# Attention of one transformer block: the head-half fold in three parts, a running minimum, and value products between the two turns of a step

### What is the reference?

```python
qkv = (layernorm(x, ln1_g, ln1_b).reshape(B, H * W, C) @ qkv_w + qkv_b)   # q, k, v
attn = jnp.einsum('bqc,bkc->bqk', q * scale, k)
attn = attn + rel_h[..., :, None] + rel_w[..., None, :]     # 2304 x 2304 of each head
attn = jax.nn.softmax(attn, axis=-1)
out = jnp.einsum('bqk,bkc->bqc', attn, v)
out = out @ proj_w + proj_b
x = shortcut + out                                          # then layer norm and MLP
```

### What was edited?

DVE's sum of the two halves becomes a copy of both by ACT, and POOL adds them. The fold moves to turn buffer 1 and is cut in three, one query tile in each of steps 4, 5 and 6, ahead of the second turn. The negated query scale turns the scores' sign, so that each score instruction takes its running minimum from the one before and the three reductions for the exponential's bias fall away. Within a step PE runs turn, product, turn, product in place of two turns and two products. DVE's lead wait for the turns goes. The diff leaves out the constants, the semaphores and the sign of the query bias.

```diff
@@ -425,7 +425,7 @@
                     wait(act, lo_done, t - 2)
                     col = 3 * u + oc
                     if u < 2:
-                        bias, scale = con["q_bias"][:, col:col + 1], SCALE
+                        bias, scale = con["q_bias"][:, col:col + 1], -SCALE
                     else:
                         bias, scale = con["qk_b"][:, col:col + 1], 1.0
                     act.activation(yq[oc][:, :], ps[oc][:, 0:CH], ACT.Identity, scale=scale,
@@ -647,20 +647,19 @@
         probs = [n_.sb(f"probs{i}", [P, TOK]) for i in range(6)]
         pT_hi = [n_.sb(f"pT_hi{i}", [P, CH], F32R) for i in range(6)]
         pT_lo = [n_.sb(f"pT_lo{i}", [P, CH], F32R) for i in range(6)]
-        mx = [n_.sb(f"max{i}", [P, 3]) for i in range(6)]
-        nmax = [n_.sb(f"negmax{i}", [P, 1]) for i in range(6)]
+        low = [n_.sb(f"low{i}", [P, 3]) for i in range(6)]
         sums = [n_.sb(f"sums{i}", [P, 3, 3]) for i in range(2)]
         total = [n_.sb(f"total{i}", [P, 3]) for i in range(2)]
         rinv = [n_.sb(f"rinv{i}", [P, 3]) for i in range(2)]
         oT = [n_.sb(f"oT{i}", [P, 2, CH]) for i in range(2)]
-        halves = n_.sb("halves", [P, 3, HD])
+        halves = n_.sb("halves", [P, 2, 3, HD])
         o = [n_.sb(f"o{i}", [P, 3, HD]) for i in range(2)]
         w_raw = n_.sb("pr_w_raw", [P, KC * C])
         score_ps = n_.ps("score_ps", [P, 2, 512])
         turn_ps = [n_.ps(f"turn_ps{i}", [P, 2, 512]) for i in range(2)]
         out_ps = n_.ps("out_ps", [P, 2, 512])
         WIDE = CH // 2
-        fold_ps = turn_ps[0][:, :, WIDE:2 * WIDE].rearrange("p r (t d) -> p r t d", d=HD)
+        fold_ps = turn_ps[1][:, :, WIDE:2 * WIDE].rearrange("p r (t d) -> p r t d", d=HD)
         turned_half = [turn_ps[i][:, :, 0:WIDE].rearrange("p r (t i) -> p r t i", i=HD) for i in range(2)]
         row_tiles = [slice(0, HD), slice(HD, P)]
 
@@ -769,18 +768,22 @@
             @block.gpsimd
             def _(pool):
                 def weigh(g, p):
-                    pool.wait_ge(summed, g - 1)
+                    pool.wait_ge(halved, g - 1)
                     pool.wait_ge(inverted, 2 * g - 2)
                     if not none(g - 4):
                         pool.wait_ge(o_out[p], 16 * ((g - 2) // 2))
-                    pool.tensor_tensor(o[p][:, :, :], halves[:, :, :],
+                    pool.tensor_tensor(o[p][:, :, :], halves[:, 0, :, :], halves[:, 1, :, :], ALU.add).then_inc(summed, 1)
+                    pool.wait_ge(summed, g - 1)
+                    pool.tensor_tensor(o[p][:, :, :], o[p][:, :, :],
                                        rinv[p][:, :].unsqueeze(2).to_broadcast([P, 3, HD]), ALU.mult).then_inc(normed, 1)
 
                 def step(g, p, s):
-                    if s == 7 and not none(g - 2):
+                    if not none(g):
+                        add_terms(g, p, s)
+                    if s == 8 and not none(g - 2):
                         weigh(g, p)
-                    if none(g):
-                        return
+
+                def add_terms(g, p, s):
                     n, qt, c = 9 * g + s, s // 3, s % 3
                     if s == 0:
                         pool.wait_ge(rel_in[p], 96 * (g // 2) + 96)
@@ -808,12 +811,11 @@
                                              start=(i == 0), stop=(i == 2))
                     return last
 
-                def fold(p):
-                    for t in range(3):
-                        for a in range(2):
-                            for r, rows in enumerate(row_tiles):
-                                last = pe.matmul(fold_ps[:, r, t, :], oT[p][rows, a, t * P:(t + 1) * P], con["fold"][rows, :],
-                                                 start=(a == 0), stop=(a == 1))
+                def fold(p, t):
+                    for a in range(2):
+                        for r, rows in enumerate(row_tiles):
+                            last = pe.matmul(fold_ps[:, r, t, :], oT[p][rows, a, t * P:(t + 1) * P], con["fold"][rows, :],
+                                             start=(a == 0), stop=(a == 1))
                     return last
 
                 def step(g, p, s):
@@ -826,34 +828,35 @@
                     if not none(g):
                         wait(pe, added, n)
                         scores(p, qt, c, (g // NCH % 2) * TOK).then_inc(scored, 1)
-                    if s == 4 and not none(g - 2):
-
-                        pe.wait_ge(oT_done, g - 1)
-                        pe.wait_ge(lo_done, TT * (g - 1) + 3 if not none(g - 1) else TT * GROUPS)
-                        fold(p).then_inc(folded, 1)
-                    turn = earlier(g, p, s, 11)
-                    if s == 5 and turn and not none(g - 2):
-                        pe.wait_ge(summed, g - 1)
-                    if turn:
-                        g2, p2, u = turn
-                        if u % 3 == 0:
-                            pe.wait_ge(exped, 9 * g2 + 6 + u // 3 + 1)
-                        for kt in (2 * u, 2 * u + 1):
+                    turn, product = earlier(g, p, s, 11), earlier(g, p, s, 12)
+                    folds = s in (4, 5, 6) and not none(g - 2)
+                    if turn and turn[2] % 3 == 0:
+                        pe.wait_ge(exped, 9 * turn[0] + 6 + turn[2] // 3 + 1)
+                    if product and product[2] % 3 == 0:
+                        pe.wait_ge(v_in[product[2] // 3], 16 * (product[0] // NCH) + 16)
+                    for i in range(2):
+                        if turn:
+                            g2, p2, u = turn
+                            kt = 2 * u + i
                             wait(pe, lo_done, TT * g2 + kt - 1)
+                            if i and folds:
+                                wait(pe, oT_done, g - 1)
+                                fold(p, s - 4).then_inc(folded, 1)
                             for t in range(3):
                                 for r, rows in enumerate(row_tiles):
-                                    last = pe.transpose(turn_ps[kt % 2][:, r, t * HD:(t + 1) * HD],
+                                    last = pe.transpose(turn_ps[i][:, r, t * HD:(t + 1) * HD],
                                                         probs[3 * p2 + t][rows, kt * P:(kt + 1) * P],
                                                         con["ident"][rows, rows])
                             last.then_inc(turned, 1)
-                    product = earlier(g, p, s, 12)
-                    if product:
-                        g2, p2, u = product
-                        if u % 3 == 0:
-                            pe.wait_ge(v_in[u // 3], 16 * (g2 // NCH) + 16)
-                        if u == 0:
-                            wait(pe, oT_done, g2)
-                        for kt in (2 * u, 2 * u + 1):
+                        elif i and folds:
+                            pe.wait_ge(lo_done, TT * GROUPS)
+                            pe.wait_ge(oT_done, g - 1)
+                            fold(p, s - 4).then_inc(folded, 1)
+                        if product:
+                            g2, p2, u = product
+                            kt = 2 * u + i
+                            if kt == 0:
+                                wait(pe, oT_done, g2)
                             pe.wait_ge(lo_done, TT * g2 + kt + 1)
                             for q, part in enumerate((pT_hi, pT_lo)):
                                 for r, rows in enumerate(row_tiles):
@@ -865,42 +868,27 @@
 
             @block.vector
             def _(v):
-                def score_waits(g, p, s):
-                    if none(g):
-                        return
-                    n, c = 9 * g + s, s % 3
-
-                    wait(v, turned, TT * (g - 2) + 6 * (c + 1) if not none(g - 2) else 0)
-                    v.wait_ge(scored, n + 1)
-                    v.wait_ge(biased, n + 1)
-
                 def step(g, p, s):
                     n, qt, c = 9 * g + s, s // 3, s % 3
                     tile = 3 * p + qt
-                    score_waits(g, p, s)
                     if not none(g):
+                        v.wait_ge(biased, n + 1)
+                        v.wait_ge(scored, n + 1)
                         v.tensor_tensor_reduce(
                             out=probs[tile][:, c * KEYS:(c + 1) * KEYS].rearrange("p (a b) -> p a b", b=CH),
                             in0=score_ps[:, :, 0:CH], in1=bias[c][:, :].rearrange("p (a b) -> p a b", b=CH),
-                            scale=1.0, scalar=LOWEST, op0=ALU.add, op1=ALU.max,
-                            accum_out=mx[tile][:, c:c + 1]).then_inc(added, 1)
+                            scale=1.0, scalar=low[tile][:, c - 1:c] if c else HIGHEST, op0=ALU.add, op1=ALU.min,
+                            accum_out=low[tile][:, c:c + 1]).then_inc(added, 1)
                     turn = earlier(g, p, s, 11)
                     if turn:
                         g2, p2, u = turn
                         for kt in (2 * u, 2 * u + 1):
```

(32 more changed lines are left out.)

### Where does the old version spend its time?

One profiled execution on the slowest core, in us unless ns is written; L12 is line 12 of the kernel. 1 busy time (PEld: TensorE's weight loads), 2 busy tenths in 40 slices (PEclk: granted clock), 3 DMA queues, 4 the chain that ended last, 5 costly groups with the idle time before them and its releaser, 6 DMA issues. The chain is left out here.

```text
span 2972.4 us, 71018 instructions
## 1 busy us (share of the span) xinstructions
PE 2825.3 (95%) x27108; PEld 2598.7 (87%) x27108; DVE 1969.4 (66%) x4248; ACT 1582.3 (53%) x3444; POOL 1260.4 (42%) x1539
## 2 busy tenths in 40 slices
PE   6999997999999999999999999898999999999999
PEld 6999985888888888888888888788999999999999
DVE  7632326988998899889988999676443443443443
ACT  4433325888888888888888888543111111111110
POOL 3200007777777777777777777364000001000000
PEclk9999997999999999999999999999999999999999
DMA  5568773122122221221221211287310115210101
GB/s 161 188 199 255 221 235 116 42 56 67 37 67 50 47 68 45 53 67 36 68 55 43 67 46 36 94 280 221 142 48 33 48 48 184 86 48 32 47 18 48
DMA packets 274834, 274.96 MB, mean 93 GB/s; under 512 B 98241, under 2 KB 247233, under 8 KB 274433
## 3 DMA queue, kind: packets, MB, share of 16 engines
q1 hardware_dynamic: 265232, 229.99, 26.6%
q0 software_dynamic: 9328, 41.29, 4.4%
HBM read 172.36 MB, written 98.87 MB: 91 GB/s over the span
## 5 line engine op out<-in xcount | busy, mean ns | idle before, releaser
L793 POOL TENSOR_TENSOR pr_o<-rel 128x384 f32<-128x384 f32 x864 | 704.6, 840 | 107.3 <-DVE max L882 78.3
L892 DVE TENSOR_TENSOR pT_lo<-turn_ps,pT_hi 128x384 fp32r<-128x384 f32 x1296 | 659.8, 551 | 117.5 <-ACT pT_hi L931 111.7
L931 ACT ACTIVATE pT_hi<-turn_ps 128x384 fp32r<-128x384 f32 x1296 | 565.4, 489 | 211.2 <-PE turn_ps L845 207.9
L944 ACT ACTIVATE probs<-probs,negmax 128x768 f32<-128x768 f32 x648 | 608.0, 938 | 15.1 <-DVE negmax L897 15.1
L860 PE MATMUL out_ps<-pT_hi,values 64*128 64x384 f32 x2592 | 497.4, 377 | 0.0
L845 PEld LDWEIGHTS turn_ps<-ident,probs 64*128 64x128 f32 x7776 | 376.5, 139 | 132.2 <-DVE halves L902 68.2
L845 PE MATMUL turn_ps<-ident,probs 64*128 64x64 f32 x7776 | 436.8, 229 | 47.1 <-DVE halves L902 45.2
L860 PE MATMUL out_ps<-pT_lo,values 64*128 64x384 f32 x2592 | 440.7, 332 | 0.0
L882 DVE CUSTOM_DVE_ANT_0 probs<-score_ps,pr_o 128x768 f32<-128x768 f32 x432 | 411.0, 951 | 31.1 <-PE score_ps L807 9.9
L793 POOL TENSOR_TENSOR bias<-rel 128x384 f32<-128x384 f32 x432 | 354.0, 840 | 29.8 <-DVE max L882 25.9
L1388 ACT ACTIVATE pr_o<-ml_h_ps,ml_b 128x384 f32<-128x384 f32 x96 | 55.7, 582 | 497.4 <-PE ml_h_ps L1206 497.3
(11 more groups left out here) (144 smaller groups left out, 5291.0 us busy)
## 6 DMA issues: line engine op xcount, KB each, us to landing
qk_parts<-qkv_parts SPq DMA_DIRECT2D x72, 384.0 KB, 2.8
ml_raw<-in_w_up SPq DMA_DIRECT2D x16, 1152.0 KB, 6.1
ml_raw<-in_w_down SPq DMA_DIRECT2D x16, 1152.0 KB, 5.4
rel_q<-qk_parts POOLq DMA_DIRECT2D x48, 288.0 KB, 4.7
v_parts<-qkv_parts SPq DMA_DIRECT2D x36, 384.0 KB, 4.2
queries<-qk_parts SPq DMA_DIRECT2D x72, 192.0 KB, 3.5
keys<-qk_parts SPq DMA_DIRECT2D x48, 288.0 KB, 6.3
keys<-qk_parts SPq DMA_DIRECT2D x72, 192.0 KB, 3.4
```

The source lines that it names most:

```text
L793: last = pool.tensor_tensor(bias[c][:, half * CH:(half + 1) * CH].rearrange("p (a h w) -> p a h w", h=BH, w=BW), rows, cols, ALU.add)
L892: v.tensor_tensor(in_token_order(pT_lo[kt % 6][:, :]), turned_half[kt % 2], in_token_order(pT_hi[kt % 6][:, :].bitcast(F32)), ALU.subtract ...
L931: act.activation(in_token_order(pT_hi[kt % 6][:, :]), turned_half[kt % 2], ACT.Copy).then_inc(hi_done, 1)
L944: act.activation(at, at, ACT.Exp, bias=nmax[tile][:, 0:1], accum_out=sums[p2][:, qt, c:c + 1]).then_inc(exped, 1)
```

### How long did it take before?

| what | before |
|---|---|
| time, median of 3 runs (lowest, highest) | 2981.21 us (2977.24, 2982.19) |
| the profiled execution: its time, its span | 2974.01 us, 2972.4 us |
| attention, roughly 500 to 2050 us of the span: PE, DVE, ACT, POOL busy | 1469.73, 1363.70, 1234.06, 1131.65 of 1550 us |
| 1000 to 1200 us: PE, PEld, DVE, ACT, POOL busy | 190.97, 162.05, 180.92, 168.58, 153.23 of 200 us |
| granted TensorE clock there | 1.00 of full speed |
| same stretch, PE waits for DVE's sum of halves | 6.9 us, 11 times |
| same stretch, PE waits for DVE's low parts ahead of the fold | 2.7 us, 10 times |
| same stretch, DVE waits for ACT's high parts | 15.3 us, 20 times |
| mean of one: high part on ACT, low part on DVE, copy of the product (oT) on ACT | 489, 551, 813 ns |
| mean of one: sum of halves, negated maximum (three a group) on DVE | 547, 145 ns |

### Did it help?

New time over old: 0.9886, so faster.

| what | after |
|---|---|
| time, median of 4 runs (lowest, highest) | 2943.41 us (2941.59, 2958.38) |
| ratio to the kernel before (2981.7 us beside it) | 0.9886, 95% interval 0.9852 to 0.9919 |
| span of the profiled execution | 2940.0 us (before 2972.4) |
| 1000 to 1200 us: PE, PEld, DVE, ACT, POOL busy | 192.01, 162.75, 181.95, 179.21, 162.03 of 200 us |

The account below looks back on a forecast made before the run. Bound by the loop through the single score buffer, DVE and PE nearly full; a 19.75 us group becomes 6 x 1.95 + 3 x 2.3 + 0.5 = 19.1, 19.35 with turn-product changes: 35 us less, 2947 us (2915 to 2988).

Parts of the forecast that it names:

- a whole stretch of 1.6 us: Fold step of the kernel before: takes 3.55 us, 1.6 us above an ordinary step.
- three steps of 2.3 us: Fold in three parts: 0.43 us of PE work a step, some 0.1 us fitting into PE's slack.
- 0.5 us for ScalarE's lateness and its new copy: Group's fold steps: 0.3 us DVE waiting in step 6 for the halves' copy, about 0.2 us from ACT's late product copy.
- 0.6 us for TensorE's wait for the sum of the halves: Step after the fold, kernel before: turns wait 0.64 us for DVE's sum, counted as 0.6 us a group.
- I see nothing in the change that shortens this loop: Ordinary step's score-buffer loop, 1.95 us: nothing shortens it, save three maximum reductions a group, 145 ns each.
- The way to the other side: Second turn some 0.35 us later delays DVE's next add: 0.1 us in 648 steps, 65 us, ending about 3000 us.
- Its own terms: Attention group: 19.75 us before, 19.35 us after; stated as 0.4 to 0.5 us a group less, 35 us in all.

### Why was the prediction near in its sum, and which of its steps missed?

The prediction was 2947 us, 35 us less than before; measured were 2943.41 us, 38 us less, with a ratio of 0.9886 (0.9852 to 0.9919).

**The main cause: the fold cut in three.** The prediction said that twelve fold matmuls in one block cost a whole stretch of 1.6 us, while thirds of them partly vanish into slack that each step has. The runs show it in both directions. With the split alone put into the kernel before, it took 2949.63 us, a ratio of 0.9893 (0.9877 to 0.991), as fast as the whole change; with the split alone undone in the changed kernel, it took 2983.72 us, a ratio of 1.0014 (1.0004 to 1.0023), as slow as before. One step had 3.06 us with the whole fold and 2.17 us with a third of it, beside 2.03 us for a step without.

**The fold steps were priced too high, for the slack was mis-sized.** The prediction let 0.1 us of each third (0.43 us of work) vanish into the slack, took three steps of 2.3 us, and added 0.5 us for ScalarE's lateness and its new copy: 7.4 us. The steps 4, 5 and 6 took 2.17 + 2.11 + 2.47 = 6.75 us by the starts of the adds. The first two are only 0.14 and 0.08 us above an ordinary step. The slack stands in TensorE's weight loads, which wait 0.38 us for the add ahead of the scores of an ordinary step of the changed kernel, and not at all behind a third of the fold. In 2.47 us is a cost that came in kind as foreseen: VectorE's low part waits 0.58 us for ScalarE's copy of the halves, for which 0.3 us were put.

**The kernel before came out right in the sum, not in its parts.** The prediction made up a group of eight steps of 1.95 us, the fold step, and 0.6 us for TensorE's wait for the sum of the halves: 19.75 us, and 19.77 us were measured. But the step with that wait of 0.64 us took 2.12 us, 0.17 us above an ordinary one. The rest stood in step 3, which took 2.32 us, as VectorE waits 0.41 us there for high parts behind ScalarE's copy of the product. The change cut step 3 to 2.11 us, a gain that the prediction did not have; with turns and products put back into the old order it took 2.23 us.

**"I see nothing in the change that shortens this loop": the loop got longer.** The prediction held the ordinary step at 1.95 us. The add that takes its start value from the running minimum in memory lasts 1013 ns against 950 ns with a constant, and it stands in the loop from score matmul to score matmul; those steps took 2.03 us. The prediction priced the reductions that fall away (three of 145 ns) and not the operand that comes in. With the running minimum alone undone the kernel took 2939.54 us, a ratio of 0.9858 (0.9839 to 0.9877) against 0.9906 (0.989 to 0.9923) with it on the same chip: this part of the change costs 14 us by the ratios and 13 us by the steps (0.18 us a group). One profiled execution of each shows only 3 us of it, as the heads' boundaries happened to be longer in the faster kernel's. The Trainium skill says of such operands, in "DVE: scalar operands, raw-bit mode, write accounting and state across instructions", section "1. Scalar operands", that a per-partition scalar does not take up the second tensor stream. The trace agrees so far as both tensor inputs stay in one instruction; it is the 63 ns beside it that decided.

**The heads' boundaries were not in the sum.** GpSimd's product of a group's output moved behind its position terms in step 8. The store waits for it, the load of the last third of the next head's values stands behind the store in the same queue, and TensorE waits for that load ahead of the turns: 13.9 us in eleven waits, none before. The third group of a head, which first uses them, took 20.25 us against 19.02 us. With the split alone in the kernel before, where the same load is waited for behind the turns, it took 19.96 us against 19.19 us. With the loads moved ahead of the store in the changed kernel these groups took 19.02 us and the kernel 2929.64 us, a ratio of 0.9823 (0.9807 to 0.984). The Trainium skill advises in "DMA: Bandwidth & Descriptors", section "Rules for kernel authors", to issue a transfer early and wait late; the trace agrees, as the load issued six steps (12.9 us) earlier cost nothing.

**The way to the other side did not come true.** The prediction's way to a slower kernel was that the second turn, moved behind a product, would hold back each next add by 0.1 us (65 us in all, which on top of 2947 us would be 3012 us, not about 3000 us). The ordinary steps with a constant start, in the kernel with the running minimum undone, took 1.97 us against 1.95 us before. And with the order inside the step alone undone, a group took 19.17 us against 19.02 us: the order helps, by 0.15 us, for a product between the turns covers a wait for a late low part. In time the two were not told apart (2957.56 us, ratio 0.9925, 0.9901 to 0.9948).

**The start of the attention lost 5 us.** The first add of the third group of all came at 498.43 us against 493.28 us. Of this 1 us lay ahead of the first add, and 1.7 us in the first twelve steps, which took 2.50 to 2.65 us each in place of 2.39 to 2.48 us. In them TensorE was at 0.50 of full speed in both kernels (1.2 of 2.4 GHz). From 481 to 489 us the granted clock was 0.95 in the kernel before and still 0.50 in the changed one, after TensorE had been busy for 14.84 and 13.69 of the 26 us ahead of that; from 489 us on it was 0.98. The two steps there took 5.64 us against 3.75 us. What made the clock rise later is not shown.

So the forecast of 35 us came out near by errors that cancelled, which is luck. Its own terms give 0.40 us a group, 29 us, and not 35 us. An ordinary group gained 0.75 us (19.77 to 19.02 us), 54 us over 72 groups; about 14 us were given back at the heads and 5 us at the start, and the profiled executions are 32 us apart. What the copy by ScalarE in place of VectorE's sum is worth by itself was not run, nor were the other turn buffer and the dropped wait of VectorE. By subtraction the three together would be 0.2 us a group: the split alone gave 19.19 us, the whole change 19.02 us, and in between lie the order (0.15 us better) and the running minimum (0.18 us worse).

### What carries over to other kernels?

Where a short loop between two engines sets the pace, side work belongs in pieces about as small as the slack of one turn of the loop: twelve matmuls in one block made their step 1.0 us longer, and in three parts the group took 0.44 us less. Look for that slack in the rows of the weight loads too. Judge an instruction that disappears against an operand that appears by where each stands, not by busy time: 0.38 us in the loop outweighed 0.44 us beside it. And after moving work on an engine that seems idle, follow its semaphore into the DMA queue, and see what stands behind the transfer that it releases.

### What did the runs show of the hardware that was not expected?

The combined add and minimum over 128 x 768 elements took 1011 to 1018 ns when its start value was a column in memory and 948 to 958 ns when it was a constant, with the same tensor inputs, in all four kernels that had both; with the start turned back into a constant the same adds took 950 to 955 ns. And TensorE's matmul rows do not show how much room a step has: in an ordinary step of 2.03 us the row of the score matmuls shows no idle time before it, while its weight loads wait 0.38 us for the add. With the whole fold in it, the step took 3.29 us, and that wait was gone.
